# Delta rule: the order in which VectorE gates z and builds the attention triangles, and the shape of the products for the transposed blocks

## The diff under test

Two things change. VectorE's list at the end of an iteration runs `gate_z 0`, `attend 0`, `output 3`, `gate_z 1`, `add_y`, `attend 1`, where it ran `attend 0`, `gate_z 0`, `output 3`, `attend 1`, `gate_z 1`, `add_y`. The transposed blocks are formed by two products per unit, each with 32 weight columns and 32 moving columns, in place of one with 64 weight columns and 64 moving ones, of whose result two quarters were read; the two results now lie on partitions 64 to 95 and 0 to 31 of the same 32 columns, and the two copies read them there.

```diff
--- before.py
+++ after.py
@@ -362,10 +362,6 @@
 
             return None if final and b + 1 >= B else after(hk, b, 1)
 
-        def odd(a):
-
-            return a.rearrange("p (n two b) -> p n two b", two=2, b=BLK)[:, :, 1, :]
-
         def units(a, n=P):
             return a.rearrange("p (u t) -> p u t", t=n)
 
@@ -559,7 +555,10 @@
                     pe.wait_ge(inits, INITS)
                     pe.wait_ge(t1_act, it + 1)
                     for u in range(U):
-                        last = nc.tensor.matmul(XTB[HALF:P, u * HALF:(u + 1) * HALF], T1[:, u, :], odd(XA[:, u, :]), start=True, stop=True)
+                        for n in (1, 0):
+                            here, right = slice(2 * n * BLK, (2 * n + 1) * BLK), slice((2 * n + 1) * BLK, (2 * n + 2) * BLK)
+                            last = nc.tensor.matmul(XTB[here, u * BLK:(u + 1) * BLK], T1[:, u, (1 - n) * BLK:(2 - n) * BLK], XA[:, u, right],
+                                                    start=True, stop=True)
                     last.then_inc(xt_ready, 1)
 
                 def level_t2(g):
@@ -809,7 +808,7 @@
                 act.wait_ge(nk_ready, it + 1)
                 store_values(0)
                 act.wait_ge(xt_ready, it + 1)
-                nc.scalar.activation(XTa[b % 2][HALF:3 * BLK, :, 3 * BLK:P], units(XTB[HALF:3 * BLK], HALF)[:, :, BLK:HALF], ACT.Copy).then_inc(xt_act, 1)
+                nc.scalar.activation(XTa[b % 2][HALF:3 * BLK, :, 3 * BLK:P], units(XTB[HALF:3 * BLK, 0:U * BLK], BLK), ACT.Copy).then_inc(xt_act, 1)
                 store_values(1)
                 act.wait_ge(t2_ready, it * 2 + 2)
                 nc.scalar.activation(group(T2, 1)[HALF:P], units(TWO[1][HALF:P, 0:GU * HALF], HALF), ACT.Copy).then_inc(t2_stored[1], 1)
@@ -1098,7 +1097,7 @@
                 nc.vector.tensor_copy(X[BLK:HALF, :, 0:BLK], units(X21B[BLK:HALF, 0:U * BLK], BLK)).then_inc(x21_stored, 1)
                 taps_of_keys(3, 4)
                 dve.wait_ge(xt_ready, it + 1)
-                nc.vector.tensor_copy(XA[0:BLK, :, BLK:HALF], units(XTB[3 * BLK:P], HALF)[:, :, 0:BLK]).then_inc(xt_dve, 1)
+                nc.vector.tensor_copy(XA[0:BLK, :, BLK:HALF], units(XTB[0:BLK, 0:U * BLK], BLK)).then_inc(xt_dve, 1)
                 dve.wait_ge(t2_ready, it * 2 + 1)
                 nc.vector.tensor_copy(group(T2, 0)[HALF:P], units(TWO[0][HALF:P, 0:GU * HALF], HALF)).then_inc(t2_stored[0], 1)
                 taps_of_keys(5)
@@ -1135,16 +1134,16 @@
                 taps_of_values(3, 4)
                 right_side(3)
                 taps_of_values(5)
+                if values is not None:
+                    gate_z(*values, 0)
                 if keys is not None:
                     attend(keys, 0)
-                if values is not None:
-                    gate_z(*values, 0)
                 output(3)
-                if keys is not None:
-                    attend(keys, 1)
                 if values is not None:
                     gate_z(*values, 1)
                 add_y(it, before, 1)
+                if keys is not None:
+                    attend(keys, 1)
             iterations(dve, body)
             mean_squares(ITERS, B - 1)
             for e in range(HH):
```

## The program it belongs to

```python
qkv = jnp.einsum('btc,dc->btd', x, W_qkv)
z = jnp.einsum('btc,dc->btd', x, W_z)
# ... causal convolution of four taps over qkv, q and k scaled to norm 1
def step(S, inp):
    q_t, k_t, v_t, b_t, d_t = inp
    Sk = jnp.einsum('bhi,bhipj->bhpj', k_t, S)
    dv = b_t[..., None] * (v_t - Sk)
    upd = jnp.einsum('bhi,bhpj->bhipj', k_t, dv)
    S = S * d_t[:, :, None, :, None] + upd
    o = jnp.einsum('bhi,bhipj->bhpj', q_t, S)
    return (S, o)
S_final, outs = jax.lax.scan(step, S0, (qT, kT, vT, bT, dT))
rms = jax.lax.rsqrt(jnp.mean(out * out, axis=-1, keepdims=True) + EPS_RMS)
out = out * rms * norm_w
out = out.reshape(Bq, Tq, VD) * jax.nn.silu(z)
y = jnp.einsum('btd,cd->btc', out, W_out)
```

## The kernel as it stood

| what | value |
|---|---|
| time, median of 3 runs | 3229.71 us (3223.51 to 3233.84) |
| profiled execution | 3235.75 us, span 3233.7 us |
| TensorE matmul busy | 2849.6 us (88%) |
| TensorE weight loads | 1831.9 us (57%) |
| VectorE busy | 2188.4 us (68%) |
| ScalarE busy | 1398.2 us (43%) |
| GpSimd busy | 1765.7 us (55%) |
| mean granted TensorE clock | 0.944 |

### Its profile

The page is one execution under the profiler, slowest core; times in us unless marked ns, Lnnn a source line. Parts: engine busy times, 40 slices in busy tenths (PEclk is TensorE's granted clock), DMA queues, the critical chain, the costliest instruction groups (busy, mean ns, idle before and its releaser), DMA issues. The chain is left out here.

```text
span 3233.7 us, 61656 instructions
## 1 busy us (share of the span) xinstructions
PE 2849.6 (88%) x17732; PEld 1831.9 (57%) x17732; DVE 2188.4 (68%) x5572; ACT 1398.2 (43%) x4007; POOL 1765.7 (55%) x4471
## 2 busy tenths in 40 slices
PE   4399999999999999999999999999639928999988
PEld 3266666666666666666666666666425514444345
DVE  4477878888788788887888878787571217556521
ACT  2254545555545555455555555554221103455621
POOL 1577777777777777777777777777001043320000
PEclk8699999999999999999999999999859958999989
DMA  1122121221212212212122121221020011010000
GB/s 65 29 59 54 42 63 48 51 57 40 63 50 52 57 39 60 53 44 60 43 62 53 44 59 43 62 53 27 22 76 0 20 50 52 32 42 39 2 1 26
DMA packets 256222, 145.35 MB, mean 45 GB/s; under 512 B 219020, under 2 KB 229260, under 8 KB 254988
## 3 DMA queue, kind: packets, MB, share of 16 engines
q1 hardware_dynamic: 254700, 140.16, 16.3%
q10 hardware_dynamic: 1152, 0.69, 0.1%
HBM read 116.52 MB, written 23.86 MB: 43 GB/s over the span
## 5 line engine op out<-in xcount | busy, mean ns | idle before, releaser
L881 POOL TENSOR_TENSOR gd_tmp<-gd_W,gd_dg 128x60 f32<-128x60 f32 (+24 forms) x1984 | 547.8, 276 | 301.7 <-DMA gd_dg<-lt_blocks 149.6
L884 POOL TENSOR_TENSOR gd_W<-gd_W,gd_tmp 128x60 f32<-128x60 f32 (+24 forms) x1984 | 562.2, 283 | 157.5 <-POOL gd_tmp L881 2.0
L477 PE MATMUL bank<-xnT,gd_wvz 128*128 128x512 f32 x1024 | 483.4, 595 | 17.3 <-DMA gd_wvz<-in_w_vz 14.3
L920 DVE SCALAR_TENSOR_TENSOR gd_cvv<-bank,gd_cw,gd_cvv 128x511 f32<-128x511 f32 (+2 forms) x384 | 285.4, 743 | 67.3 <-ACT gd_cvv L726 64.9
L920 DVE SCALAR_TENSOR_TENSOR gd_kq<-bank,gd_cw,gd_kq 128x511 f32<-128x511 f32 (+2 forms) x384 | 287.2, 749 | 44.4 <-ACT gd_kq L721 33.6
L465 PE MATMUL bank<-xnT,gd_wkq 128*128 128x512 f32 x512 | 261.4, 642 | 59.0 <-DVE gd_zs L943 38.0
L1805 DVE TENSOR_REDUCE at_mx<-bank 128x1 f32<-128x512 f32 (+3 forms) x352 | 208.4, 637 | 125.0 <-PE bank L1590 114.3
L477 PEld LDWEIGHTS bank<-xnT,gd_wvz 128*128 128x128 f32 x1024 | 184.8, 191 | 151.5 <-issue 141.0
L514 PE MATMUL bank<-gd_wo,gd_gated 128*128 128x256 f32 x1040 | 260.2, 384 | 1.7 <-DVE x L1006 0.9
L1686 ACT ACTIVATE at_prob<-bank 128x512 f32<-128x512 f32 x320 | 180.3, 596 | 119.2 <-PE bank L1606 58.2
L792 ACT ACTIVATE gd_qss<-bank,gd_gt 128x128 f32<-128x128 f32 x384 | 119.9, 363 | 234.4 <-PE bank L595 234.4
(11 more groups left out here) (198 smaller groups left out, 6276.2 us busy)
## 6 DMA issues: line engine op xcount, KB each, us to landing
gd_gm<-decay_rows SPq DMA_DIRECT2D x64, 512.0 KB, 3.7
gd_dg<-lt_blocks SPq DMA_DIRECT2D x256, 128.0 KB, 2.7
at_qp<-q_parts SPq DMA_DIRECT2D x8, 1152.0 KB
gd_wvz<-in_w_vz SPq DMA_DIRECT2D x16, 512.0 KB, 4.0
lt_blocks<-gd_Nt SPq DMA_DIRECT2D x256, 32.0 KB, 1.7
xt_blocks<-gd_W SPq DMA_DIRECT2D x256, 32.0 KB, 2.0
gd_XTa<-xt_blocks SPq DMA_DIRECT2D x256, 32.0 KB, 2.1
spl_basis<-in_spl_basis SPq DMA_DIRECT2D x16, 320.0 KB, 2.9
```

The costliest lines, as they stand in the source:

```text
L477: last = nc.tensor.matmul(PJ[m % 2][:], wvz[:, c, m * D:(m + 1) * D], xnT[:, c, b * T:(b + 1) * T], start=(c == 0), stop=(c == CK - 1))
L881: nc.gpsimd.tensor_tensor(part, W[:, 0:rows, s:s + 1].broadcast_to((P, rows, cols)), dg[:, s:s + 1, s + 1:].broadcast_to((P, rows, cols)), ...
L884: last = nc.gpsimd.tensor_tensor(W[:, 0:rows, s + 1:], W[:, 0:rows, s + 1:], part, ALU.add)
L920: return nc.vector.scalar_tensor_tensor(dst[:, s:], bank[:, 0:T - s], cw[b][:, n, k:k + 1], dst[:, s:], ALU.mult, ALU.add)
```

## Timing with the edit

Change in run time: -0.63%.

| what | before | after |
|---|---|---|
| time, median (range) | 3231.78 us, 6 runs (3223.51 to 3241.41) | 3210.80 us, 6 runs (3201.76 to 3216.33) |
| ratio | | 0.9937, 95% interval 0.9916 to 0.9958 |
| TensorE matmul busy | 2849.6 us | 2792.0 us |
| VectorE busy | 2188.4 us | 2181.3 us |
| mean granted clock | 0.944 | 0.949 |

The account below looks back on a forecast made before the run. VectorE's unshortened list was taken to bound each iteration, so only its wait for TensorE could go: 64 x 0.21 to 0.28 us, 13 to 18 us off 3229.7 us, giving 3212 to 3217 us. Forecast 3216 us, range 3206 to 3228 us.

Parts of the forecast that it names:

- VectorE's list is what the end of the ordinary period hangs on; TensorE's gain beyond its wait is lost: Delta rule, iteration seam: TensorE ready 0.88 us earlier, VectorE's list only reordered; the remaining 0.6 us becomes TensorE waiting for VectorE.
- The earlier z brings TensorE's 0.43 us forward to the last block product: Second key projection: z handed over before the second attention triangles removes TensorE's 0.43 us wait; it then works almost without gap.
- The narrow products save 0.45 us: Transposed blocks: TensorE's 1.08 us falls to the 0.63 us of the first level's 32 narrow products, saving 0.45 us.
- VectorE loses no instruction, so 0.21 to 0.28 us per iteration is the most to be had: Last inverse block's copy: only VectorE's wait can go, 0.25 less 0.04 us, or 0.28 us by the loop's mean.
- 64 iterations times the gain per iteration: Whole delta-rule loop: 64 x 0.21 to 64 x 0.28 us, 13 to 18 us off 3229.7 us.
- The strongest way to slower, narrow products without overlap and triangles that hold up X21: Block products: 32 narrow products cost 1.3 us, late triangles delay as z did; some 0.2 us per iteration, 3243 us; slower 0.05.

## Afterwards

### Why the prediction was right, and where its steps missed

The change took the kernel from 3231.8 to 3210.8 us, ratio 0.9937 (0.9916 to 0.9958), and when timed again from 3239.9 to 3209.2 us. I had forecast 3216 us, 13.7 us below the 3229.7 us measured then, so direction and range held. The gain has two causes of about equal size. The first is that the transposed blocks are formed by narrow products, which let VectorE's copy of the last inverse block go ahead without its 0.25 us wait and let another copy start earlier. With the narrow products alone the ordinary period fell from 32.89 to 32.52 us and the kernel by 12 us (ratio 0.9970, 0.9958 to 0.9982) and 16 us (0.9953, 0.9938 to 0.9967). The second is VectorE's new order, which gave 15 us on top of them where both were timed on one chip, by way of the round in which the inverses are made, and not by the path that I had forecast.

That the forecast came within 5 us of the measured time was in part luck. My sum gave each of 64 iterations 0.21 us, from VectorE's wait alone. The runs show 0.39 us in each ordinary iteration, part of which was lost to the second round, and 15 us from an order whose forecast path gave nothing. My 13.7 us are thus near what the narrow products gave alone (12 and 16 us), and for another reason than mine; both changes together gave 21 us and, when timed again, 31 us.

1. **VectorE's list is what the end of the ordinary period hangs on; TensorE's gain beyond its wait is lost.** Right. TensorE lost a wait of 0.43 us and 0.66 us of work between the key projections and the 64-wide level, 1.09 us in all, and the period fell by 0.39 us; TensorE stands 0.87 us before X21 now, where it stood 0.19 us.

2. **The earlier z brings TensorE's 0.43 us forward to the last block product.** Missed. The step treated TensorE's list from the key projections on as almost free of waits, though X21 needs VectorE's copy of the first level, which comes after the key taps. The row was in the timeline of the kernel before:

```profile
1281.66 0.66 PE L555 MATMUL bank<-gd_T,gd_XTa 128*32 128x32 f32 x16 [0.19 <-DVE gd_T L1094]
```

TensorE waited there 0.19 us although z had held it up 0.43 us earlier, so it could only wait longer once z no longer did. With the order changed alone, TensorE waited 0.88 us there, VectorE's 0.25 us stayed, the period stayed at 32.89 us, and the kernel took 3231.35 us against 3234.85 us (ratio 0.9991, 0.9978 to 1.0005). The sum did not suffer by it, because the narrow products lie behind that copy and took the whole 0.25 us by themselves.

3. **The narrow products save 0.45 us.** A little low. X21 and the old transposed products took 1.67 us (1281.66 to 1283.33), X21 and the new ones 1.01 us, so 0.66 us; the timeline of the changed kernel shows the last X21 products and the first narrow ones between each other, which go to different partitions.

4. **VectorE loses no instruction, so 0.21 to 0.28 us per iteration is the most to be had.** The term was too small: 0.39 us. (64 x 0.21 us is 13.4 us, so the sum's upper end was 3216 us and not 3217 us.) The wait of 0.25 us went whole, and not 0.04 us less, and the missing 0.14 us is the copy of the transposed block. That copy read partitions 96 to 127 and now reads 0 to 31, as the tap ahead of it does. In the kernel before, it started 0.03 us after the tap's end (1282.81 + 1.53) and took 0.42 us:

```profile
1282.81 1.53 DVE L920 SCALAR_TENSOR_TENSOR gd_kq<-bank,gd_cw,gd_kq 128x511 f32<-128x511 f32 x2
1284.37 0.42 DVE L1101 COPY gd_XTa<-bank 32x256 f32<-32x256 f32 x1
```

Now it starts 0.09 us before that end and takes 0.40 us. With the block put on partitions 96 to 127 again and all else changed, the period was 32.64 us; with the old spacing of columns on partitions 0 to 31 it was 32.51 us. Each of these two kernels ran once, and the periods are medians of 44. A rival is that the copy no longer moves data across partitions. VectorE's copy of the first level speaks against it: it reads and writes partitions 32 to 63, and behind a tap that reads from partition 0 it started 0.03 us after the tap's end in the changed kernel too (1198.45 + 2.32, then 1200.80). The Trainium skill, "VectorE: DVE Perf Modes", section "Two Vector instructions with no wait between them", has it that an instruction is held until all earlier ones have finished when its input starts in another group of 32 partitions than the last read of that memory. By that rule the old copy is held behind the tap and the new one is not, and the traces of the kernel before, of the changed kernel and of the two variants agree.

5. **64 iterations times the gain per iteration.** Missed by what it left out. Beside the compute chain runs a second round: GpSimd's substitution, then stores and loads that SyncE issues one after another, then substitution again. GpSimd waited for the load of its input in nearly every iteration, 143.7 us over 54 waits before and 155.8 us over 60 after. In the kernel before, its mean round was 22.2 us of substitution, 8.9 us from the first store of the inverses to the end of the issue of the next loads, and 2.7 us more until the next substitution began: 33.8 us, longer than an ordinary period (32.89 us). After the change it was 33.34 us beside 32.50 us. The difference was waited out elsewhere, mostly in the periods that are not ordinary. Shorter ordinary periods ran into it: with the narrow products alone, 44 ordinary periods gave 16.5 us (1449.3 to 1432.8), but VectorE's waits for the inverse blocks rose from 13.8 to 24.0 us and the last four periods took 128.2 us in place of 123.3 us. With 6 of the 31 substitution steps left out, so that the inverses stay unfinished, those waits vanished and the 2.7 us became 6.8 us, as GpSimd now waited for VectorE first: the kernel before fell by 28 us, with the narrow products it fell by a further 18 us, and the order made a difference of 1.6 us, which is within the noise.

6. **What the order is worth.** No measurable difference alone (at most 7 us by the interval), 15 us on top of the narrow products (3224.31 to 3209.22 us on one chip), none that can be measured once the second round is shortened. Its effect thus needs the second round: with both changes that round took 33.34 and 33.37 us, with the narrow products alone 33.54 and 33.64 us. The ordinary periods were the same, and the other 15 took 540.6 us against 554.9 us. The difference lies between the first store of the inverses and the end of the issue of the next loads, on average over 59 rounds 8.43 us in both executions with both changes and 8.76 and 8.75 us in the two with the narrow products alone; it was 8.93 us in the kernel before and 8.97 us with the order alone, so the order by itself does not shorten that stretch. One ordinary round of the kernel with the narrow products alone, in the timeline of SyncE's queue:

```profile
1166.62 3.31 SPq L394 DMA_DIRECT2D xt_blocks<-gd_W  x4
1170.05 2.00 SPq L381 DMA_DIRECT2D lt_blocks<-gd_Nt  x4
1173.32 1.71 SPq L387 DMA_DIRECT2D gd_dg<-lt_blocks  x4
```

and one of the changed kernel, on the same chip:

```profile
1165.83 2.54 SPq L394 DMA_DIRECT2D xt_blocks<-gd_W  x4
1168.49 2.00 SPq L381 DMA_DIRECT2D lt_blocks<-gd_Nt  x4
1171.76 1.71 SPq L387 DMA_DIRECT2D gd_dg<-lt_blocks  x4
```

Four stores of the same shape took 3.31 us to issue in the one and 2.54 us in the other. This pair shows how far one round can differ from another, not the usual difference: on average these four stores took 3.12 us with the narrow products alone and 2.99 us with both changes, the next four 2.41 and 2.29 us. What in the order shortens them, and why it does so only beside the narrow products, was not tried and stays open.

7. **The strongest way to slower, narrow products without overlap and triangles that hold up X21.** Neither came. TensorE waited for the triangles before X21 once in the loop, for 1.0 us, and X21 and the narrow products together took 1.01 us, less than X21 and the wide ones (1.67 us).

A rival for the order's 15 us was the granted clock. In some passages over the loop's end the key projections ran at the lower level after TensorE had stood for about 2 us; in the kernel before, first the timeline and then the sums of two stretches:

```profile
1514.99 5.39 PE L465 MATMUL bank<-xnT,gd_wkq 128*128 128x512 f32 x8 [1.98 <-issue]
```

```profile
1513.00:1515.00 2.00, 0.02 (x2) 0.02 (x1) 1.96 (x6) 1.13 (x7) 1.69 (x6) 1.00 0.01 4
1515.00:1517.00 2.00, 2.00 (x3) 0.97 (x4) 1.03 (x4) 0.00 (x0) 0.36 (x2) 0.51 0.30 49
```

The first number behind the GpSimd column is the granted clock: 1.00, then 0.51, which is the lower of the two levels (1.2 and 2.4 GHz). The eight products took 5.39 us there and 3.60 us at the higher level. This held in 9 of 14 passages before and in 2 of 14 after, which flatters the profiled execution of the changed kernel. But where both changes and the narrow products alone were timed side by side, the profiled executions had 4 of 14 and 3 of 14 such passages, with 15 us between the kernels, so the clock does not make that difference.

### What to carry to other kernels

A wait that is removed pays only up to the next point where the two engines meet again: look for the next copy that TensorE needs from VectorE, not for the gap alone. When a side chain (here GpSimd with its stores and loads) has no slack of its own, a saving in the main chain can be worth less than its count of iterations, and a change that shows nothing alone can be worth 15 us beside another. Equal mean periods are no sign of it: the two were 33.81 and 33.95 us in the kernel before, but also 33.46 and 33.61 us with the short substitution, where the side chain held nothing up. The sign is an engine that waits for its own DMA in nearly every round. Place a PSUM result in the same group of 32 partitions that the VectorE instruction ahead of its copy reads; here that was worth 0.14 us per iteration.

### What was not expected of the hardware

- A VectorE copy of 32 x 256 elements cost 0.14 us more per iteration when it read partitions 96 to 127 than when it read 0 to 31 like its forerunner.
- 32 narrow products and 16 others of the same width, to other partitions, took 1.01 us together, less than the 1.08 us of the 16 wide ones alone.
- Four stores of 32 KB each took between 2.5 and 3.9 us to issue in the changed kernel, from round to round; with the substitution six steps shorter, which moves them to another point of the iteration, they took 2.52 to 2.55 us in every round.
